# Placing edges for a graph layer: masks and values spread by ScalarE, one product per group, and a part of the layer norm's moments computed later

## The chip, the cores and the metric

The kernel runs on one core of a Trainium2 chip. Its metric is the time of one execution on the device, in microseconds, as the median over runs; lower is better.

## The reference

One transformer-like layer over N = 3125 nodes of width D = 256, with 50000 weighted edges:

```python
xn = _layernorm(x)
x = x + relu(segment_sum(edge_weight[:, None] * xn[dst], src, 3125) @ W_gnn)
      + linear_attention(xn; wq, wk, wv, wo, biases)
x = x + moe_ffn(_layernorm(x); gamma, beta, Wr, br, W1, b1, W2, b2)   # 8 experts, 2 per node
```

The graph term is the sum of gathered rows per target node. Since the product with `W_gnn` is linear, the kernel takes it first: it stores `table = xn @ W_gnn` and sums weighted rows of `table`.

## The kernel before

Nodes are cut into NT = 25 tiles of T = 125. Edges lie in SBUF as 128 partitions by J = 391 columns, and the columns fall into NW = 17 groups of COLS = 23.

The kernel has a front part and a main stage. **The front part** does two things. It norms each tile, multiplies it by `W_gnn` and stores it to `table`. And it places edges: for every tile and group of columns it finds the edges whose target lies in the tile, ranks them, and moves their fields to slots, so that the main stage can gather and sum 128 edges at a time. **The main stage** (from line 684 for GpSimd) gathers 450 blocks of table rows by `slot_col`, sums them with one-hot matrices, and computes attention, routing and the experts beside it. It starts when VectorE has written `slot_row`, `slot_w` and `slot_col` (L1159 to L1162) and raised `slots_set` (L1173); GpSimd, SyncE and VectorE wait for that.

Placing, step by step. VectorE makes `mask[:, t, j]` = 1 where edge j's target lies in tile t (L1079), and `seen`, its running sum within each group (L1084). It fills `vals`, six bf16 fields per edge: row, two halves of the source number, and the weight in three pieces (L1088 to L1096). It sums what overflows from group to group (`spilled`, `spill_at`, `spill_b`; L1100 to L1103). Then, per group w of 23 columns:

- TensorE: prefix matmuls that rank the edges in their tile over all partitions, in a first half (L840, L841) and a second (L840 to L846).
- VectorE: reduces of both halves (`rank_f`, `spot_f`), `key` (L1111 to L1120), the one-hot of the rank, `hot_lane` (L1126), and `fields` = mask x vals, one product for each of the six fields (L1135), over 600 elements: 24 columns (one of the next group, or the pad) by 25 tiles, in an order of pairs of columns, tile, column in the pair.
- TensorE: 23 + 8 matmuls that place the fields (L856, L859), called the placing matmuls. ScalarE copies the result (L752).

`fields` and `hot_lane` have two buffers. A tile's way is: ScalarE norms it in place (L732), TensorE transposes it (L869), ScalarE copies that to `xn_all` (L742), TensorE multiplies (L879), ScalarE copies to `g_out` (L748), SyncE stores it (L575). The PSUM tiles of this way have one buffer each. The norm needs the tile's mean and inverse deviation, which `moments` computes on VectorE: for tiles 0 to 4 ahead of the masks, for 5 to 24 between the masks and the scans. Tiles 5 to 24 come in one load of 2500 KB (`x_loaded[1]`), tiles 0 to 4 in an earlier one.

The order of all this is one hand-made table, `front()`. It gives each step a position; all engines walk the same sorted list, and each issues those steps that are its own. Steps of a group sit at 10w (first prefix), 10w+2 (second), 10w+4 (`hot`, `field`), 10w+15 (`place`). Tile t's steps `xturn` and `gee` sit at -30 + 4.5t and -27 + 4.5t. An engine does not pass a step that waits. In `front()`'s loops of the engines, `xturn` of ScalarE includes the norm of the tile.

When `front()` is through, SyncE fills `extra`, a table in DRAM for edges that find no slot, with zeros in eight transfers (L579), and waits for them before it goes on.

## Time and profile before

| what | us |
|---|---|
| median of 3 runs | 1137.12 |
| lowest, highest | 1136.21, 1140.66 |
| profiled execution, own time | 1139.93 |
| its span | 1138.0 |
| PE busy | 857.4 |
| DVE (VectorE) busy | 666.4 |
| POOL (GpSimd) busy | 621.7 |
| ACT (ScalarE) busy | 235.5 |

The mean granted clock of TensorE was 0.837 of full speed. In the profile PE is TensorE's matmuls, PEld its weight loads, DVE VectorE, ACT ScalarE, POOL GpSimd, SP SyncE, and SPq and the like the queue of an engine. Times in the views are in us from the start of the span. A row of the order of time reads: start, duration, engine, line, operation, output<-input, shapes, count; behind it in brackets the idle time before it and what ended that.

### The profile page before, as it was taken

How to read it: one execution, taken by the hardware profiler on the slowest of the kernel's cores; microseconds unless marked ns; L12 is line 12 of the kernel's file. 1: busy time of each engine (PE TensorE's matmuls, PEld its weight loads, DVE VectorE, ACT ScalarE, POOL GpSimd, SP SyncE). 2: the span in 40 equal slices, each digit the busy share in tenths (PEclk: the TensorE clock that was granted, in tenths of full speed). 3: DMA queues.
4: the chain of work that ended last, by engine and by line, in shares of the span. 5: the costliest groups of instructions: out<-in, count | busy, mean ns of one | idle time of the engine just before them, and what ended most of it. 6: DMA issues, size and time to landing. Idle time of an engine off the chain costs nothing.

```text
span 1138.0 us, 14896 instructions
## 1 busy us (share of the span) xinstructions
PE 857.4 (75%) x4316; PEld 658.0 (58%) x4316; DVE 666.4 (59%) x1845; ACT 235.5 (21%) x550; POOL 621.7 (55%) x571
## 2 busy tenths in 40 slices
PE   1227766449998577978887788887978887878995
PEld 1115555439997355856665556565756565656774
DVE  6598999946776586565536455464545455552221
ACT  1003310004543120012212111120201121212442
POOL 0000000047777666767777777777777777741332
PEclk9658987769999767579889879697978889878998
DMA  5201121056556733444445444444444454433232
GB/s 157 71 9 33 33 78 54 1 168 194 136 133 165 268 93 97 110 125 118 128 114 131 111 132 117 125 115 124 105 109 123 117 126 114 121 74 72 47 57 33
DMA packets 81313, 120.56 MB, mean 106 GB/s; under 512 B 16593, under 2 KB 62272, under 8 KB 81236
## 3 DMA queue, kind: packets, MB, share of 16 engines
q0 software_dynamic: 36064, 72.86, 26.6%
q1 hardware_dynamic: 40164, 40.53, 11.9%
q10 hardware_dynamic: 5008, 6.22, 1.8%
q8 instruction: 39, 0.64, 0.2%
q14 instruction: 38, 0.31, 0.1%
HBM read 90.96 MB, written 28.55 MB: 105 GB/s over the span
## 4 chain that ended last, share of the span: by engine, by line
PE 38%; DVE 19%; DMA 18%; issue 12%; POOL 10%; ACT 2%; ACTq 1%; SPq 1%; POOLq 1%; DVEq 0%
PE bank L899 11%; DMA rows<-table,slot_col 7%; POOL rows L690 7%; DMA out<-y,x_blk 5%; DVE fields L1135 4%; PE bank L912 4%; DMA x_in<-in_x 3%; POOL out L709 3%; DVE hot_lane L1126 2%; PE bank L909 2%; DVE seen L1084 2%; PE bank L1000 2%; DMA x<-base 2%; PE bank L1009 1%; PE bank L1021 1%
## 5 line engine op out<-in xcount | busy, mean ns | idle before, releaser
L690 POOL DMA_INDIRECT rows<-table,slot_col x450 | 463.0, 1029 | 386.5 <-DVEq L1173 236.1
L899 PE MATMUL bank<-rows,onehot 128*125 128x256 f32 x900 | 304.2, 447 | 89.1 <-DMA rows<-table,slot_col 88.7
L899 PEld LDWEIGHTS bank<-rows,onehot 128*125 128x125 f32 x900 | 172.4, 217 | 138.8 <-DMA rows<-table,slot_col 97.0
L709 POOL DMA_INDIRECT out<-y,x_blk x56 | 91.7, 1638 | 101.3 <-DMA out<-y,x_blk 55.4
L1383 DVE TENSOR_TENSOR h_l<-bank,h_h 128x512 fp32r<-128x512 f32 x56 | 38.7, 691 | 128.7 <-ACT h_h L816 128.6
L699 POOL DMA_INDIRECT routed<-z,to_row x50 | 64.5, 1290 | 23.0 <-issue 21.5
L1188 DVE TENSOR_TENSOR onehot<-lane_row,slot_row 128x750 f32<-128x750 f32 x75 | 70.3, 937 | 8.4 <-PE bank L899 5.3
L1021 PE MATMUL bank<-w2h,h_h 128*128 x224 | 72.4, 323 | 0.0
L1190 DVE TENSOR_TENSOR onehot<-onehot,slot_w 128x750 f32<-128x750 f32 x75 | 70.6, 941 | 2.6
L1135 DVE TENSOR_TENSOR fields<-mask,vals 128x600 bf16<-128x600 bf16 x102 | 70.8, 763 | 0.0
L856 PE MATMUL bank<-fields,hot_lane 128*128 128x150 bf16 x391 | 43.7, 286 | 33.4 <-issue 33.4
L1380 DVE TENSOR_TENSOR x_l<-bank,x_h 128x256 fp32r<-128x256 f32 x56 | 23.3, 417 | 75.3 <-ACT x_h L806 75.3
L1022 PE MATMUL bank<-w2l,h_h 128*128 x224 | 66.4, 296 | 0.0
L1023 PE MATMUL bank<-w2h,h_l 128*128 x224 | 66.3, 296 | 0.0
L856 PEld LDWEIGHTS bank<-fields,hot_lane 128*128 128x128 bf16 x391 | 40.8, 150 | 35.9 <-issue 35.6
L811 ACT ACTIVATE h<-bank 128x512 f32<-128x512 f32 x56 | 33.4, 597 | 131.2 <-PE bank L1002 131.2
L821 ACT ACTIVATE y<-bank,x_blk 128x256 f32<-128x256 f32 x56 | 26.5, 474 | 152.2 <-PE bank L1023 152.2
L1000 PE MATMUL bank<-w1h,x_h 128*128 x112 | 56.0, 500 | 0.0
L879 PE MATMUL bank<-wg_s,xn_all 128*125 128x256 f32 x100 | 35.1, 484 | 20.2 <-ACT xn_all L742 20.2
L1021 PEld LDWEIGHTS bank<-w2h,h_h 128*128 128x128 f32 x224 | 45.4, 202 | 7.6 <-issue 0.9
L1001 PE MATMUL bank<-w1l,x_h 128*128 x112 | 49.4, 441 | 0.0
L1002 PE MATMUL bank<-w1h,x_l 128*128 x112 | 49.3, 441 | 0.0
(243 smaller groups left out, 1512.9 us busy)
## 6 DMA issues: line engine op xcount, KB each, us to landing
x_blk<-routed SPq DMA_DIRECT2D x56, 129.0 KB, 2.8
rows<-table,slot_col POOLq DMA_INDIRECT x450, 3.0
w2l<-in_L_ffn_W SPq DMA_DIRECT2D x8, 512.0 KB, 10.7
w1l<-in_L_ffn_W ACTq DMA_DIRECT2D x8, 512.0 KB
table<-g_out SPq DMA_DIRECT2D x25, 125.0 KB
extra<-zeros SPq DMA_DIRECT2D x8, 390.6 KB
x_keep<-in_x SPq DMA_DIRECT2D x25, 125.0 KB
extra_in<-extra SPq DMA_DIRECT2D x25, 125.0 KB
```

The source lines that it names most:

```text
L690: pool.indirect_dma_start(rows[:, x_ % RING, :], None, table, bass.IndirectOffsetOnAxis(ap=slot_col[:, x_ // C, x_ % C:x_ % C + 1], axis=0))\
L699: pool.indirect_dma_start(routed, bass.IndirectOffsetOnAxis(ap=to_row[0:T, p % 2, b, k:k + 1], axis=0), z[0:T, p % 2, b, k, :], None).then ...
L709: pool.indirect_dma_start(out, bass.IndirectOffsetOnAxis(ap=x_blk[:, k % XBUF, D + 1:ROW].bitcast(I32), axis=0), y[:, k % YBUF, :], None, ...
L856: pe.matmul(place_p[w % 2].rearrange("p (f t) -> p f t", f=FIELDS), hot_lane[:, w % 2, :, j], fields[:, w % 2, :, j // 2, :, j % 2], start ...
L899: pe.matmul(agg[t % 2][0:T, :], onehot[:, (i * parts_of(0) + part) % 2, x_ % PER_PAIR % PART, :], rows[:, x_ % RING, :], start=c == 0, sto ...
L1000: pe.matmul(h_p, x_h[:, k % 2, c, :], high, start=False, stop=False)
L1021: pe.matmul(y_p, h_h[:, c, :], high, start=False, stop=False)
L1022: pe.matmul(y_p, h_h[:, c, :], low, start=False, stop=False)
L1023: m = pe.matmul(y_p, h_l[:, c, :], high, start=False, stop=c == HC - 1)
L1135: m = dve.tensor_tensor(fields[:, w % 2, f, :, :, :], mask[:, :, lo:lo + n].rearrange("p t (a u) -> p a t u", u=2), vals[:, f, lo:lo + n]. ...
L1188: s(dve.tensor_tensor(now, iota_row[:, :].unsqueeze(1).to_broadcast([P, hi - lo, T]), row_of.unsqueeze(2).to_broadcast([P, hi - lo, T]), A ...
L1190: dve.tensor_tensor(now, now, w_of.unsqueeze(2).to_broadcast([P, hi - lo, T]), ALU.mult).then_inc(onehot_set, 1)
```

## The change

Five things are changed.

1. ScalarE gets a step `spread` for each group w, at position 10w - 5. It copies the group's mask to `mask_pair` and the group's six fields of `vals`, each repeated for the 25 tiles, to `vals_pair`, in the order in which the product writes: seven copies of 600 elements. Both have one buffer, so the step waits for the product of the group before (`field_set`); the first waits for `vals` (`vals_set`).
2. VectorE's six products per group become one over 3600 elements, each operand dense, with the mask repeated for the six fields. It waits for the spreading (`spread_set`).
3. `moments(5, 25)` moves from ahead of the scans to behind `spill_b`, and stands right before the groups. The table gives the tiles other positions: tiles 0 to 4 at -40 + 4t, tiles 5 to 24 at 8 + 6.4(t - 5), `gee` 3 later.
4. VectorE's subtraction for `bias_rows` moves from behind the groups into group 5, ahead of its product.
5. For room in SBUF `over_w` and `below` share other tiles, `flag` is bf16, and `zeros` has 200 elements for 800, which the eight transfers to `extra` read four times over.

```diff
@@ front()
+        at.append((10 * w - 5, 4, "spread", w, 0))
     for t in range(NT):
-        at.append((-30 + 4.5 * t, 5, "xturn", t, 0))
-        at.append((-27 + 4.5 * t, 6, "gee", t, 0))
+        x_ = -40 + 4 * t if t < LN_SPLIT else 8 + 6.4 * (t - LN_SPLIT)
+        at.append((x_, 5, "xturn", t, 0))
+        at.append((x_ + 3, 6, "gee", t, 0))
@@ tiles
-            zeros = sb("zeros", [P, 800], F32, placing)
+            zeros = sb("zeros", [P, 200], F32, placing)
+            mask_pair = sb("mask_pair", [P, (COLS + 1) // 2, NT, 2], BF16, placing)
+            vals_pair = sb("vals_pair", [P, FIELDS, (COLS + 1) // 2, NT, 2], BF16, placing)
-            flag = sb("flag", [P, NW, COLS + SPILL], F32, placing)
+            flag = sb("flag", [P, NW, COLS + SPILL], BF16, placing)
@@ sync
-                sp.dma_start(extra.rearrange("(p a) n -> p (a n)", p=T)[:, k * w:(k + 1) * w], zeros[0:T, 0:w]).then_inc(zeros_out, 16)
+                sp.dma_start(extra.rearrange("(p a) n -> p (a n)", p=T)[:, k * w:(k + 1) * w].rearrange("p (r n) -> p r n", r=4), zeros[0:T, :].unsqueeze(1).to_broadcast([T, 4, w // 4])).then_inc(zeros_out, 16)
@@ scalar
+                if name == "spread":
+                    w = i
+                    lo, n = w * COLS, COLS + 1
+                    if not w:
+                        act.wait_ge(vals_set, 1)
+                    if w:
+                        act.wait_ge(field_set, w)
+                    act.activation(mask_pair[:, :, :, :], mask[:, :, lo:lo + n].rearrange("p t (a u) -> p a t u", u=2), ACT.Copy)
+                    for f in range(FIELDS):
+                        m = act.activation(vals_pair[:, f, :, :, :],
+                                           vals[:, f, lo:lo + n].rearrange("p (a u) -> p a u", u=2).unsqueeze(2).to_broadcast([P, n // 2, NT, 2]), ACT.Copy)
+                    m.then_inc(spread_set, 1)
@@ vector
-            moments(LN_SPLIT, NT, 1)
...
-            s(dve.tensor_tensor(vals[:, 5, 0:J], rest[:, :], vals[:, 4, 0:J], ALU.subtract))
+            dve.tensor_tensor(vals[:, 5, 0:J], rest[:, :], vals[:, 4, 0:J], ALU.subtract).then_inc(vals_set, 1)
...
             dve.tensor_scalar(spill_b[:, :, :], spill_at[:, :, :], float(2 * P), None, ALU.min).then_inc(spill_set, 1)
+            moments(LN_SPLIT, NT, 1)
...
+                if name == "field" and i == 5:
+                    dve.wait_ge(bias_split, 1)
+                    dve.tensor_tensor(bias_rows[P // 4:, :], bias_in[P // 4:, :], bias_rows[P // 4:, :].bitcast(F32), ALU.subtract).then_inc(bias_split, 1)
                 if name == "field":
...
-                    for f in range(FIELDS):
-                        m = dve.tensor_tensor(fields[:, w % 2, f, :, :, :], mask[:, :, lo:lo + n].rearrange("p t (a u) -> p a t u", u=2),
-                                              vals[:, f, lo:lo + n].rearrange("p (a u) -> p a u", u=2).unsqueeze(2).to_broadcast([P, n // 2, NT, 2]),
-                                              ALU.mult)
-                    m.then_inc(field_set, 1)
+                    dve.wait_ge(spread_set, w + 1)
+                    dve.tensor_tensor(fields[:, w % 2, :, :, :, :].rearrange("p f a t u -> p f (a t u)"),
+                                      mask_pair[:, :, :, :].rearrange("p a t u -> p (a t u)").unsqueeze(1).to_broadcast([P, FIELDS, (COLS + 1) * NT]),
+                                      vals_pair[:, :, :, :, :].rearrange("p f a t u -> p f (a t u)"), ALU.mult).then_inc(field_set, 1)
```

ScalarE's queue from its copy of group 1's places to its copy of group 2's, before:

```order
L752 ACTIVATE places<-bank 128x150 [waits placed]
L755 ACTIVATE bias_rows<-bias_in 40x768 [waits small_in]
L748 ACTIVATE g_out<-bank 125x256 [waits g_stored0,g_mm]
L732 ACTIVATE x_in<-x_in,rs 125x256 [waits x_ready]
L742 ACTIVATE xn_all<-bank 128x2x125 [waits xn_turned]
L748 ACTIVATE g_out<-bank 125x256 [waits g_stored1,g_mm]
L732 ACTIVATE x_in<-x_in,rs 125x256 [waits x_ready]
L742 ACTIVATE xn_all<-bank 128x2x125 [waits xn_turned]
L752 ACTIVATE places<-bank 128x150 [waits placed]
```

The same stretch now:

```order
L769 ACTIVATE places<-bank 128x150 [waits placed]
L772 ACTIVATE bias_rows<-bias_in 40x768 [waits small_in]
L761 ACTIVATE mask_pair<-mask 128x600 [waits field_set]
L763 ACTIVATE vals_pair<-vals 128x600 x6
L737 ACTIVATE x_in<-x_in,rs 125x256 [waits x_ready]
L747 ACTIVATE xn_all<-bank 128x2x125 [waits xn_turned]
L753 ACTIVATE g_out<-bank 125x256 [waits g_stored0,g_mm]
L737 ACTIVATE x_in<-x_in,rs 125x256 [waits x_ready]
L747 ACTIVATE xn_all<-bank 128x2x125 [waits xn_turned]
L769 ACTIVATE places<-bank 128x150 [waits placed]
```

The seven copies of group 3's spreading stand ahead of the norm of tile 8 (`x_in<-x_in,rs`), and the first of them waits for VectorE's product of group 2.

TensorE's queue around the prefix matmuls of group 3 now, from the transposes of tile 8 to the last of the second half:

```order
L886 MATMUL bank<-ident,x_in 128x125 [waits xn_t_set,x_normed]
L886 MATMUL bank<-ident,x_in 128x125
L857 MATMUL bank<-seen,ones_b 128x275 [waits half_ranked]
L858 MATMUL bank<-mask,below_b 128x275
L896 MATMUL bank<-wg_s,xn_all 125x256 [waits g_copied,xn_t_set]
L896 MATMUL bank<-wg_s,xn_all 125x256
L857 MATMUL bank<-seen,ones_b 128x300 [waits half_ranked]
L858 MATMUL bank<-mask,below_b 128x300
L862 MATMUL bank<-mask,big_b 128x200
L863 MATMUL bank<-spill_b,ident_b 128x200
```

The same ten rows stood around group 3 before, with tile 13 for tile 8. What has changed is what `x_normed` stands behind on ScalarE. Of groups 1 to 13 each now has the transposes of one or two tiles between the placing matmuls before it and the second half of its prefix.

VectorE's queue now, from the last of `vals` to the first reduce of group 0:

```order
L1112 TENSOR_TENSOR vals<-rest,vals 128x391 [waits dve_step]
L1116 TENSOR_SCALAR spilled<-bank 128x425 [waits counted]
L1118 TENSOR_TENSOR spill_at<-spill_at,spilled 128x25 [waits dve_step] x16
L1119 TENSOR_SCALAR spill_b<-spill_at 128x425 [waits dve_step]
L1073 BN_STATS stat<-x_in 125x6 [waits x_loaded1]
L1073 BN_STATS stat<-x_in 125x6 x19
L1076 BN_AGGR mv<-stat 125x2 [waits dve_step]
L1076 BN_AGGR mv<-stat 125x2 x19
...
L1128 TENSOR_REDUCE rank_f<-bank 128x11 [waits prefix_mm]
```

The moments (`BN_STATS` and what follows) stood ahead of the 25 scans, and the wait for `x_loaded1` with them.

## Rows read from the trace of the kernel before

**Rows 1.** The page's slices: VectorE's busy tenths, 40 slices of 28.4 us.

```profile
DVE  6598999946776586565536455464545455552221
```

**Rows 2.** The chain of waits, 50 to 240 us: start, duration, what.

```profile
53.01 21.59 DVE seen L1084 x25
...
222.61 2.31 DVE hot_lane L1126
...
228.54 3.04 PE bank L856 x23
...
239.35 1.15 POOL rows L690
```

**Rows 3.** Order of time, VectorE, 20 to 84 us.

```profile
23.32 4.37 DVE L1079 TENSOR_SCALAR mask<-tile_b 128x391 bf16<-128x391 bf16 x25
42.13 6.63 DVE L1056 BATCH_NORM_STATS2 stat<-x_in 125x6 f32<-125x256 f32 x20 [14.44 <-DMA x_in<-in_x]
...
82.77 0.43 DVE L1111 TENSOR_REDUCE rank_f<-bank 128x11 f32<-128x275 f32 x1
```

**Rows 4.** Order of time, VectorE, one even group, and the products of an odd one.

```profile
136.52 1.04 DVE L1111 TENSOR_REDUCE rank_f<-bank 128x11 f32<-128x275 f32 x2
...
138.61 2.29 DVE L1126 TENSOR_TENSOR hot_lane<-lane_of,key 128x3968 bf16<-128x3968 bf16 x1
140.82 3.75 DVE L1135 TENSOR_TENSOR fields<-mask,vals 128x600 bf16<-128x600 bf16 x6
...
148.77 4.71 DVE L1135 TENSOR_TENSOR fields<-mask,vals 128x600 bf16<-128x600 bf16 x6
```

**Rows 5.** The chain of waits, one tile's way: start, duration, what.

```profile
123.67 0.49 ACT x_in L732
124.21 0.45 PE bank L869 x2
124.68 0.39 ACT xn_all L742
125.11 1.14 PE bank L879 x4
126.28 0.38 ACT g_out L748
```

**Rows 6.** ScalarE: copies of 512 elements (groups by form), then four of 1024 (order of time).

```profile
L796 ACT ACTIVATE z<-z 125x512 f32<-125x512 f32 x12 | 7.5, 622 | 0.0
...
402.98 3.88 ACT L785 ACTIVATE w1h<-w1l 128x1024 fp32r<-128x1024 f32 x4
```

**Rows 7.** Order of time, TensorE: low level, then second prefix at low and at full level.

```profile
86.13 0.68 PE L869 MATMUL bank<-ident,x_in 125*128 125x125 f32 x2 [0.96 <-ACT x_in L732]
87.28 2.07 PE L879 MATMUL bank<-wg_s,xn_all 128*125 128x256 f32 x4 [0.47 <-ACT xn_all L742]
...
90.78 0.46 PE L840 MATMUL bank<-seen,ones_b 128*128 128x300 bf16 x1
...
91.45 0.37 PE L846 MATMUL bank<-spill_b,ident_b 128*128 128x200 bf16 x1
...
110.42 0.31 PE L840 MATMUL bank<-seen,ones_b 128*128 128x300 bf16 x1
...
110.79 0.25 PE L846 MATMUL bank<-spill_b,ident_b 128*128 128x200 bf16 x1
```

**Rows 8.** Stretches: us, busy of PE, PEld, DVE, ACT, POOL, granted clock, DMA share, GB/s.

```profile
80.00:90.00 10.00, 5.47 (x14) 3.07 (x14) 8.89 (x25) 1.87 (x5) 0.00 (x0) 0.50 0.05 17
100.00:150.00 50.00, 38.73 (x299) 30.32 (x296) 45.32 (x75) 17.78 (x44) 0.00 (x0) 0.98 0.11 33
160.00:230.00 70.00, 39.47 (x302) 35.64 (x303) 66.72 (x110) 2.37 (x8) 0.00 (x0) 0.70 0.11 42
```

**Rows 9.** SyncE's queue at the zero fill, and the stretch that follows.

```profile
154.09 12.10 SPq L579 DMA_DIRECT2D extra<-zeros  x8
...
158.00:184.00 26.00, 15.33 (x111) 13.44 (x111) 24.81 (x42) 0.89 (x3) 0.00 (x0) 0.68 0.30 118
```

More of the change, by code:

```diff
@@ L278, in build @@
         key = sb("key", [P, NW, COLS + SPILL], BF16, early)
-        over_w = sb("over_w", [P, J], F32, early)
         col_now = sb("col_now", [P, 1], I32, early)
@@ L294, in build @@
             tile_f = sb("tile_f", [P, J], F32, placing)
+            over_w = tile_f
             rest = sb("rest", [P, J], F32, placing)
@@ L300, in build @@
             big_b = sb("big_b", [P, P], BF16, placing)
-            below = sb("below", [P, P], F32, placing)
+            below = rest[:, 0:P]
             below_b = sb("below_b", [P, P], BF16, placing)
@@ L430, in build @@
         g_stored = [sem(f"g_stored{i}") for i in range(2)]
+        vals_set, spread_set = sem("vals_set"), sem("spread_set")
         (mask_set, seen_set, spill_set, counted, prefix_mm, half_ranked, hot_set, field_set, placed, place_taken) = map(sem, (
@@ L1127, in _ @@
                                       ALU.is_equal).then_inc(hot_set, 1)
+                if name == "field" and i == 5:
+                    dve.wait_ge(bias_split, 1)
+                    dve.tensor_tensor(bias_rows[P // 4:, :], bias_in[P // 4:, :], bias_rows[P // 4:, :].bitcast(F32), ALU.subtract).then_inc(bias_split, 1)
                 if name == "field":
                     w = i
-                    lo, n = w * COLS, COLS
                     if w >= 2:
                         dve.wait_ge(placed, w - 1)
-                    n = COLS + 1
-                    for f in range(FIELDS):
-                        m = dve.tensor_tensor(fields[:, w % 2, f, :, :, :], mask[:, :, lo:lo + n].rearrange("p t (a u) -> p a t u", u=2),
-                                              vals[:, f, lo:lo + n].rearrange("p (a u) -> p a u", u=2).unsqueeze(2).to_broadcast([P, n // 2, NT, 2]),
-                                              ALU.mult)
-                    m.then_inc(field_set, 1)
-            dve.wait_ge(bias_split, 1)
-            dve.tensor_tensor(bias_rows[P // 4:, :], bias_in[P // 4:, :], bias_rows[P // 4:, :].bitcast(F32), ALU.subtract).then_inc(bias_split, 1)
+                    dve.wait_ge(spread_set, w + 1)
+                    dve.tensor_tensor(fields[:, w % 2, :, :, :, :].rearrange("p f a t u -> p f (a t u)"),
+                                      mask_pair[:, :, :, :].rearrange("p a t u -> p (a t u)").unsqueeze(1).to_broadcast([P, FIELDS, (COLS + 1) * NT]),
+                                      vals_pair[:, :, :, :, :].rearrange("p f a t u -> p f (a t u)"), ALU.mult).then_inc(field_set, 1)
             s(dve.tensor_scalar(flag[:, :, :], key[:, :, :], float(P), None, ALU.is_ge))
```

## The prediction

> **What bounds the kernel now.** I read the page's slices first. VectorE is busy 60% to 100% of most slices up to about 230 us, and about half of the time after that [rows 1]. The chain of waits says which of this counts. From the scans at 53.0 us it stays mostly on VectorE until its last one-hot product at 222.6 us, goes over TensorE's last placing matmuls at 228.5 us, and the first gather of the main stage follows at 239.4 us [rows 2]. Everything later hangs on that gather, so what the front part of the kernel loses or wins is lost or won one for one. The change touches nothing behind it.
>
> VectorE's order of time before the groups [rows 3]: the masks end at 27.7 us (23.32 + 4.37). Then it sits idle 14.44 us for the load of tiles 5 to 24. The moments run from 42.13 to 53.0 [rows 2], the scans and the rest until 82.8, when group 0 begins. A group on VectorE [rows 4]: 2.09 us from its first reduce to the one-hot product (136.52 to 138.61), 2.21 us for that product, 3.75 us for the six products of `fields` of an even group, 4.71 for those of an odd one. With the waits for TensorE in the early groups, the 17 groups take 145.7 us, from 82.77 to 228.5.
>
> The third thing to see is how a tile travels [rows 5]: ScalarE norms (0.49), TensorE turns (0.45), ScalarE copies (0.39), TensorE multiplies (1.14), ScalarE copies out (0.38). Each step waits for the one before, some 3.0 us a tile. Every engine works its queue in order.
>
> **The change, part by part.**
>
> *Moments behind the scans.* The scans no longer wait for the load. They start at 27.7, and 25.3 us of idle time and moments disappear ahead of them. The moments (10.8 us) come back behind `spill_b`, at 82.8 - 25.3 = 57.5 us, when the load has long landed. Group 0 begins at 68.3 us. **Gain 14.4 us.** The smaller memset of `zeros` lies in idle time, price nothing.
>
> *One product for six.* 3600 dense bf16 elements. The nearest row is the one-hot product, 3968 bf16 elements with one operand spread, 2.29 us, 2.21 from start to start [rows 4]; scaled, 2.1 us. The other bound is the rate of the six old products, 3.75 to 4.7 us for the same elements. I take 2.1, since the operands are dense. On VectorE alone that saves 1.6 to 2.6 us a group.
>
> *The spreading on ScalarE.* Seven copies of 600 elements a group, with one buffer for all groups. Four copies of 1024 elements in a row took 3.88 us, 0.97 each; one of 512 took 0.62 alone, so about 0.5 in a row [rows 6]. Between them 600 elements cost 0.60, and seven 4.2 us. Bounds: 3.6 (the rate of the 512) and 7 x 0.78 = 5.5, if pairs with gaps slow ScalarE as they slowed the odd groups of VectorE.
>
> The Trainium skill, "ScalarE: Activation LUTs", section "Rules for kernel authors", speaks against this place: simple elementwise work belongs on VectorE, up to about 3 times faster in bf16 for one source. Here VectorE's 391-element compares took 4.37/25 = 0.175 us, 0.45 ns an element [rows 3], against 1.0 ns for the copies above. So the trace agrees, with 2.2 for 3. With the seven copies on VectorE at that rate (1.9 us) a group would be 2.09 + 2.21 + 1.9 + 2.1 = 8.3 us, 17 of them 141 us, and the kernel some 18 us faster, where I forecast the opposite.
>
> *Where the wait lands.* This is the step that decides. The spreading of group w waits for the product of w-1, since that reads the buffer. Behind it on ScalarE's queue stands the norm of the next tile. TensorE's queue holds that tile's transposes ahead of the second half of the prefix matmuls of group w, in each of groups 1 to 13, since a tile comes every 6.4 positions and the stretch from spreading to second prefix is 7 long. VectorE can't finish its ranks without those. So the three engines stand in one ring: product, spreading, norm, transposes, prefix, reduces, one-hot, product. Nothing of VectorE's work (but the first reduce) lies beside the spreading.
>
> A round, at full TensorE clock: spreading 4.2; a g_out copy that stands between 0.3, norm 0.5; transposes 0.45; second prefix 0.62 (110.42 to 111.04 [rows 7]); reduces and keys 1.6 (2.09 less the first reduce); one-hot 2.2; product 2.1; five handovers of 0.04. Sum **12.2 us**, and 0.3 more where the first prefix stands there too (6, 13). In groups 1, 3, 5, 7, 8, 10 and 12 the tile's own matmul comes ahead of the prefix as well: plus 0.39 + 1.14 and two handovers, less the g_out copy, **13.5 us**. So 7 x 13.5 + 6 x 12.3 = 168.3 us for the 13 groups with tiles. Group 0 takes 6.7 (2.4 + 2.2 + 2.1; its spreading is done at about 57.5). Groups 14 to 16 have no tiles; there spreading and product, 4.2 + 0.1 + 2.1 = 6.4, equal VectorE's own 2.09 + 2.2 + 2.1: 19.3 for three. `bias_rows` (0.95) moves into group 5, on the path; behind the groups it saved nothing, as TensorE's 31 matmuls (228.5 to 232.4) covered it. Sum 6.7 + 168.3 + 19.3 + 0.95 = **195.3 us**.
>
> *TensorE's clock.* From 100 to 150 us the granted clock was 0.98 with TensorE busy 77%; from 160 to 230 it was 0.70 with 56% [rows 8]. In a round TensorE would be busy 2.6 (placing) + 0.9 + 1.5 x 1.6, some 6 of 13 us, so I take 0.70, which is 60% of the time at the low level. From 80 to 90 us it was at the low of its two levels, 0.50, that is 1.2 GHz for 2.4 [rows 8]. There transposes take 0.68, the tile's matmul 2.07, the second prefix 1.04 (90.78 to 91.82) [rows 7]: 1.6 more for a round of the long kind, 0.7 for the short kind, 15.3 in all, and 60% of that is **9.2 us**. Bounds 0 and 15.3.
>
> *The sum.* Group 0 starts at 68.3; 68.3 + 195.3 + 9.2 = 272.8 for the last product's end, against 228.5. The way from there to the first gather stays 10 us. **+44.3 us.**
>
> *Zero fill.* Its eight transfers read 200 zeros four times over in place of 800, so pieces a quarter as long. SP issues them behind the last table store, at 154.1, and they moved at 118 GB/s until 184, 31 us behind the last g_out copy [rows 9]. That copy now comes at about 249, so the fill ends at 280 to 284, and the first gather starts at about 283. SP's loads of `x_keep`, W2 and its q stores stand behind it: 0 to 4 us, cover gone. I take 0.
>
> The profiled execution took 1139.9 us (span 1138.0), 2.8 above the median of 1137.1. So 1184.2 for it, and **1181 us** for the median.
>
> **The rivals.** *Slower still (0.06):* gaps of pairs cost ScalarE 5.5 us for the spreading, or the product runs at the old rate (3.75 at least). 13 to 16 groups x 1.3 to 1.6 us is 17 to 26 us: about 1203. For it: the odd `fields` rows. Against: the one-hot product.
>
> *Faster (0.05):* the ring does not close, because the prefix matmuls of group w are through by the time the product of w-1 ends. Then VectorE's 4.3 us lie beside the spreading and ScalarE's queue is the bound: 4.2 + 0.3 + 1.54 tiles x 3.0 + 0.1 = 9.2 us a group, 13 x 9.2 + 6.7 + 19.3 + 0.95 = 146.5, last product at 214.8, 13.7 us earlier: 1123. It decides at 10.25 us a group ((228.5 - 68.3 - 27) / 13), below which the kernel is faster. For it: only that VectorE's saving and the wait removed are real. Against: the order of the two queues.
>
> *No change (0.03):* rounds of 10 to 10.7 us, so that the 14.4 are just eaten, 1137. It needs the ring and far cheaper steps than any row.
>
> **How the numbers follow.** 0.86 for the forecast: 1172 at full clock throughout to 1187 at the low one, plus 0 to 4 for the fill, less 8 for spreading at 3.6. The range 1160 to 1203 takes these and the cheaper part of the slower rival. A measurement of this kernel tells 0.5% (5.7 us) from no change. Slower 0.92 (0.86 + 0.06), same 0.03, faster 0.05.
>
> **What would show it.** Group 0's first reduce at about 68 us. Spreading: 119 ScalarE copies of about 0.6 to 0.69 us. One product of 2.1 to 2.3 us a group. In groups 1 to 13 VectorE idle some 6 to 8 us, nearly all ahead of the rank reduces and put down to TensorE, and hardly any ahead of the product; TensorE idle for the norm of ScalarE. Groups 12 to 14 us apart, the last three 6.4. The first gather near 283 us, and the stage behind it as long as before (898 us). It is wrong if groups with tiles are under 10.3 us apart, or if the time from the first gather to the end moves by more than 5 us.

## The result and the profile after

| | before | after |
|---|---|---|
| median of 4 runs, us | 1136.66 | 1188.96 |
| lowest, highest | 1135.69, 1140.66 | 1187.22, 1193.76 |
| profiled execution, its span | 1139.93, 1138.0 | 1187.22, 1185.3 |
| VectorE, ScalarE busy | 666.4, 235.5 | 629.0, 308.5 |
| first gather of the main stage at | 239.35 | 286.57 |

The changed kernel is slower, at 1.046 times the time before (95% interval 1.0419 to 1.0501). VectorE has 37 us less to do, and the kernel takes 52 us more.

The page's slices after, for the three engines of the front part (40 slices of 29.6 us):

```profile
PE   2224445564899956688897868787878878887995
DVE  6964444475477668675653526454544546452221
ACT  1225444451255312001221201121111111122442
```

In the fourth to eighth slice VectorE stood at 8, 9, 9, 9, 9 tenths [rows 1]; it stands at 4 in each now. ScalarE stands at 5 and 4 there, TensorE at 4 and 5. In these slices none of the three engines is busy for much more than half of the time. So the front part waits, each engine for another.

Order of time on VectorE, from the masks to the first product and the first round after it (start, duration, engine, line, what; in brackets idle time ahead and who ended it):

```profile
22.91 4.36 DVE L1096 TENSOR_SCALAR mask<-tile_b 128x391 bf16<-128x391 bf16 x25
27.31 21.68 DVE L1100 TENSOR_TENSOR_SCAN seen<-first_not,mask 128x391 bf16<-128x391 bf16 x25
...
57.02 6.62 DVE L1073 BATCH_NORM_STATS2 stat<-x_in 125x6 f32<-125x256 f32 x20
...
67.80 1.05 DVE L1128 TENSOR_REDUCE rank_f<-bank 128x11 f32<-128x275 f32 x2
...
69.89 2.29 DVE L1143 TENSOR_TENSOR hot_lane<-lane_of,key 128x3968 bf16<-128x3968 bf16 x1
72.10 2.03 DVE L1153 TENSOR_TENSOR fields<-mask_pair,vals_pair 128x3600 bf16<-128x3600 bf16 x1
80.32 0.44 DVE L1128 TENSOR_REDUCE rank_f<-bank 128x11 f32<-128x275 f32 x1 [6.19 <-PE bank L858]
82.98 0.47 DVE L1128 TENSOR_REDUCE rank_f<-bank 128x12 f32<-128x300 f32 x1 [2.22 <-PE bank L863]
```

The scans follow the masks with no gap, the 14.44 us of [rows 3] are gone, and group 0 begins at 67.8 for 82.77. From there the time is lost again: in the next round VectorE idles 8.4 us ahead of its rank reduces.

The chain of waits after, one round from product to product (start, duration, what):

```profile
198.20 2.04 DVE fields L1153
200.26 0.73 ACT mask_pair L761
200.99 3.55 ACT vals_pair L763 x6
204.54 0.50 ACT x_in L737
...
205.09 0.68 PE bank L886 x2
...
206.24 2.07 PE bank L896 x4
208.31 0.25 PE bank L857
...
209.09 0.47 DVE rank_f L1128
...
212.82 2.04 DVE fields L1153
```

This is the ring of the prediction: product, spreading (4.28), norm, transposes, ScalarE's copy of them, the tile's multiplication, second prefix, ranks, one-hot, product, 14.6 us in all. Between engines a step starts 0.02 to 0.05 us behind the end of the one before. Before, the chain of this stretch lay on VectorE nearly alone [rows 2].

Groups of instructions from 60 to 280 us after (busy us, mean ns, and idle time just ahead with its releasers):

```profile
L763 ACT ACTIVATE vals_pair<-vals 128x600 bf16<-128x600 bf16 x96 | 58.3, 687 | 0.0
...
L1153 DVE TENSOR_TENSOR fields<-mask_pair,vals_pair 128x3600 bf16<-128x3600 bf16 x17 | 34.5, 2028 | 0.7 <-ACT vals_pair L763 0.7
...
L1128 DVE TENSOR_REDUCE rank_f<-bank 128x11 f32<-128x275 f32 (+1 forms) x34 | 15.5, 456 | 100.6 <-PE bank L858 63.8 <-PE bank L863 36.1
...
L761 ACT ACTIVATE mask_pair<-mask 128x600 bf16<-128x600 bf16 x16 | 13.1, 817 | 40.9 <-DVE fields L1153 40.9
```

Read the last column. VectorE waits 100.6 us for TensorE and 0.7 us for the spreading that the change put in its way. Whoever looks only for idle time ahead of the product would call the spreading nearly free. ScalarE in turn waits 40.9 us for that product.

From one-hot to one-hot, groups 0 to 13 are 14.6, 12.4, 14.9, 12.4, 15.1, 14.0, 15.3, 14.8, 12.6, 14.6, 12.6, 15.0 and 13.0 us apart, the last three steps 6.3, 6.5 and 6.7. The first thirteen make 181.3 us. The main stage starts 47.2 us later than before and takes 898.7 us (1185.3 - 286.57), before 898.65. Nothing behind the front part has changed.

### The profile page after: what moved, and what is told of

Read it like the earlier page. It is cut to its first block, busy times and chain, and to the rows that moved or that the text cites. A ratio compares the mean times of both kernels' runs of the same rounds, so it can differ in the third digit from the quotient of the medians.

```text
span 1185.3 us, 14943 instructions
## 1 busy us (share of the span) xinstructions
PE 859.8 (73%) x4316; PEld 657.6 (55%) x4316; DVE 629.0 (53%) x1760; ACT 308.5 (26%) x669; POOL 623.1 (53%) x571
## 4 chain that ended last, share of the span: by engine, by line
PE 36%; DMA 16%; DVE 16%; issue 14%; POOL 10%; ACT 7%; ACTq 1%; POOLq 0%; DVEq 0%; SPq 0%
PE bank L916 10%; DMA rows<-table,slot_col 7%; POOL rows L695 7%; DMA out<-y,x_blk 5%; ACT vals_pair L763 5%; PE bank L929 3%; DVE fields L1153 3%; POOL out L714 3%; DVE seen L1100 2%; DMA x<-base 2%; PE bank L926 2%; PE bank L1017 2%; PE bank L1038 1%; PE bank L896 1%; PE bank L1026 1%
## 5 line engine op out<-in xcount | busy, mean ns | idle before, releaser
L916 PEld LDWEIGHTS bank<-rows,onehot 128*125 128x125 f32 x900 | 169.5, 214 | 146.1 <-DMA rows<-table,slot_col 111.1
L886 PE MATMUL bank<-ident,x_in 125*128 125x125 f32 x50 | 15.2, 402 | 119.8 <-ACT x_in L737 119.8
L886 PEld LDWEIGHTS bank<-ident,x_in 125*128 125x128 f32 x50 | 7.5, 193 | 126.2 <-ACT x_in L737 104.9
L1128 DVE TENSOR_REDUCE rank_f<-bank 128x11 f32<-128x275 f32 (+1 forms) x34 | 15.5, 456 | 100.6 <-PE bank L858 63.8
L763 ACT ACTIVATE vals_pair<-vals 128x600 bf16<-128x600 bf16 x102 | 62.0, 686 | 0.0
L896 PE MATMUL bank<-wg_s,xn_all 128*125 128x256 f32 x100 | 43.9, 585 | 15.6 <-ACT xn_all L747 15.5
L833 ACT ACTIVATE h_h<-bank 128x512 fp32r<-128x512 f32 x56 | 33.4, 596 | 60.3 <-PE bank L1026 60.3
```

What stands on the lines that cost most here:

```text
L763: m = act.activation(vals_pair[:, f, :, :, :], vals[:, f, lo:lo + n].rearrange("p (a u) -> p a u", u=2).unsqueeze(2).to_broadcast([P, n // ...
L896: m = pe.matmul(g_p[0:T, :], xn_all[:, k, t * T:(t + 1) * T], wg_s[:, k, :], start=k == 0, stop=k == KD - 1)
L916: pe.matmul(agg[t % 2][0:T, :], onehot[:, (i * parts_of(0) + part) % 2, x_ % PER_PAIR % PART, :], rows[:, x_ % RING, :], start=c == 0, sto ...
```

## The experiments

Unless said otherwise an edit is against the changed kernel. The groups' distances are starts of `hot_lane`. Every ratio is to the kernel before, measured beside it on the same chip. The experiments fall into three series, each on a chip of its own. The median of the kernel before was 1140.7 us in the first (moments_alone, moments_back, spread_short, tiles_and_place), 1138.8 in the second (warm, fill_early, spread_on_gpsimd, tiles3_fill_early) and 1138.3 in the third (the other four). So a difference between two medians of different series is good to some 4 us only; the ratios hold better.

### Either half of the change without the other

**moments_alone** is the kernel before with the moments moved and the new positions of the tiles, nothing else:

```diff
-            moments(LN_SPLIT, NT, 1)
...
             dve.tensor_scalar(spill_b[:, :, :], spill_at[:, :, :], float(2 * P), None, ALU.min).then_inc(spill_set, 1)
+            moments(LN_SPLIT, NT, 1)
...
-        at.append((-30 + 4.5 * t, 5, "xturn", t, 0))
-        at.append((-27 + 4.5 * t, 6, "gee", t, 0))
+        x_ = -40 + 4 * t if t < LN_SPLIT else 8 + 6.4 * (t - LN_SPLIT)
+        at.append((x_, 5, "xturn", t, 0))
+        at.append((x_ + 3, 6, "gee", t, 0))
```

> The kernel before with two parts of the change alone: the moments of tiles 5 to 24 behind spill_b, and the tiles' new positions; six products on VectorE, no spreading. Ring theory: group 0 begins at 67.8 us as in the changed kernel, a group is again VectorE's own 7.9 or 8.9 us, since nothing of ScalarE waits for VectorE, and the last product ends at 209 to 212 us for 228.5: 17 to 20 us faster than before, about 1118. Rival (the later tile positions cost time by themselves, by a slower TensorE clock or stalls in its queue): less than 10 us faster, or slower than before.

Measured: 1121.17 us (1119.12 to 1123.23), ratio 0.9839 (0.9791 to 0.9888). Run again in the third series, **moments_alone_2** gave 1121.94, ratio 0.9867 (0.9825 to 0.9909).

> The kernel moments_alone again, beside four_of_six on the same chip: 1119 to 1123 us, to tell which of the two versions is the faster.

Groups come 7.9 and 9.0 us apart by turns, from the first to the last (once 8.6). GpSimd's order of time shows the main stage starting 16.5 us sooner than before:

```profile
222.87 1.15 POOL L691 DMA_INDIRECT rows<-table,slot_col  x1 [219.59 <-DVEq L1174]
```

So one half of the change is a gain of 1.3% to 1.6%. The tiles stand at the same positions as in the changed kernel, with a tile ahead of nearly every second prefix, and do no harm by themselves: it takes the spreading to close the ring.

**moments_back** puts `moments(LN_SPLIT, NT, 1)` back ahead of the scans and keeps the rest.

```diff
+            moments(LN_SPLIT, NT, 1)
             with nc.allow_low_precision(reason="counts up to 23 are whole numbers that bf16 holds"):
...
-            moments(LN_SPLIT, NT, 1)
```

> The changed kernel with its moments again between masks and scans; spreading, product and positions as changed. Ring theory: the 14.4 us come back as a wait for the load, the groups take the same 207 us, so 14 us slower than the changed kernel, about 1203. Rival (tiles 5 to 24 normed late are what slows the groups, as ScalarE and TensorE stand idle for them at first): under 8 us slower or not at all.

Measured: 1204.82 us (1198.47 to 1207.35), ratio 1.0561 (1.0499 to 1.0623). The distances are nearly the same (14.8, 12.4, 14.9, 12.4, ..., 182.4 us over the 13 for 181.3), and the first gather is at 299.63, 13.1 us later. The two halves add up nearly: 60.3 us later than before with the one, 16.5 sooner with the other, make 43.8, where the whole change has 47.2.

### How much of the spreading is paid

**spread_short** leaves out part of the computation: from group 1 on only the mask and the first of the six fields are copied, the product reads old values for the other five.

```diff
-                    for f in range(FIELDS):
+                    for f in range(1 if w else FIELDS):
```

> The changed kernel, but from group 1 on ScalarE spreads the mask and only the first of six fields, two copies for seven (the other five fields keep group 0's values, so weights and source numbers in the slots are not the edges' own). The waits and the orders of the queues stay. Ring theory: the five copies left out, 5 x 0.59 = 2.9 us, stand wholly on the path of groups 1 to 13, 38 us in all, and of the last three hardly: about 1150. Rival (the spreading lies beside VectorE's ranks and one-hots, and TensorE's low clock is what makes the groups long): under 12 us faster than the changed kernel.

Measured: 1153.68 us (1149.3 to 1157.59), ratio 1.011 (1.0075 to 1.0145). Groups 0 to 13 are 11.8, 9.5, 12.1, 8.9, 12.3 ... us apart, the first gather is at 246.16, 40.4 us sooner. Five copies of 0.59 us less, 2.95 us a round in 13 rounds, are 38.4, and the 13 rounds make 142.4 us for 181.3, 38.9 less: the copies stand on the path with their full length. (The span behind the gather is 10 us longer here, with other numbers in the slots.)

### The tile between spreading and prefix

Two kernels give the tiles other places in the table, two in each of groups 0 to 6 and one in groups 7 to 12, behind the second prefix and ahead of the next spreading. The first also moves the placing matmuls ahead of that spreading.

```diff
@@ tiles_and_place
-        at.append((10 * w + 15, 4, "place", w, 0))
+        at.append((10 * w + 12.1, 4, "place", w, 0))
@@ tiles_and_place, tiles_behind_prefix
-        x_ = -40 + 4 * t if t < LN_SPLIT else 8 + 6.4 * (t - LN_SPLIT)
+        i = t - LN_SPLIT
+        x_ = -40 + 4 * t if i < 0 else 10 * (i // 2) + (2.2, 3.2)[i % 2] if i < 14 else 10 * (i - 7) + 2.2
...
-        at.append((x_ + 3, 6, "gee", t, 0))
+        at.append((x_ + (0.4 if i >= 0 else 3), 6, "gee", t, 0))
```

> The changed kernel with other positions only: tiles 5 to 24 behind the second prefix of a group (two tiles in each of groups 0 to 6, one in 7 to 12), and the placing matmuls of group w ahead of them (10w + 12.1 for 10w + 15). All work and all waits stay. Ring theory: no transposes stand between spreading and prefix, so the spreading lies beside VectorE's ranks; groups with two tiles take 10 to 11.5 us, with one 7.4 to 8, without 6.4, and the last product ends at 207 to 218 us for 275: 57 to 68 us faster than the changed kernel, about 1121 to 1132, faster than before. Rival (the spreading itself or its single buffer is the cost, whatever the order): groups stay at 12 us and more, within 15 us of the changed kernel.

Measured: 1132.44 us (1126.23 to 1136.83), ratio 0.9923 (0.9896 to 0.9949), first gather at 230.91. New positions for the tiles and the placing matmuls, and no instruction more or less, bring back all of the 52 us that the change cost: the kernel is 0.8% faster than before, and the first gather comes 55.7 us sooner than in the changed kernel. Spreading and product are as dear as they were (0.69 us a copy, 2.03). In group 12 ScalarE now spreads from 185.76 to 190.0, and VectorE's order of time shows the one-hot beside it and the product right behind:

```profile
188.28 2.29 DVE L1144 TENSOR_TENSOR hot_lane<-lane_of,key 128x3968 bf16<-128x3968 bf16 x1
190.49 2.03 DVE L1154 TENSOR_TENSOR fields<-mask_pair,vals_pair 128x3600 bf16<-128x3600 bf16 x1
```

> The tiles stand where tiles_and_place puts them, and the placing matmuls stay at 10w + 15. My theory (the ring closes through the tile's transposes) says that the ring is open now, but that TensorE's placing matmuls of the group before stand behind the second multiplication of a tile and keep ScalarE's copy of the places, and with it the next spreading, waiting: 9.7 to 11 us a group with a tile, last product at 253 to 256, some 20 us faster than the changed kernel, 1165 to 1174 us. If the place of the tiles alone were the cause, it would be as fast as tiles_and_place, 1132. If the place of the placing matmuls alone were, it would stay at 1189.

Measured: 1176.89 us (1175.74 to 1182.39), ratio 1.0365 (1.0324 to 1.0405). The direction is as expected, the size is not: groups 1 to 6 are 15 to 16.4 us apart and groups 7 to 12 10.8 to 12.1, where I had 9.7 to 11. Its chain of waits in a stretch with one tile a group:

```profile
221.11 0.50 ACT x_in L738
...
221.65 0.69 PE bank L887 x2
...
222.37 0.39 ACT xn_all L748
...
222.80 2.07 PE bank L897 x4
224.87 2.87 PE bank L874 x23
227.75 0.74 PE bank L877 x8
...
228.51 0.30 ACT places L770
228.81 0.62 ACT mask_pair L762
229.43 3.55 ACT vals_pair L764 x6
```

It is another ring, with VectorE not in it at all: spreading, norm, transposes, multiplication (L897), the placing matmuls of the group before (L874, L877), the copy of the places, the next spreading. The transposes and the multiplication run at the low clock level (0.69 and 2.07 [rows 7]), which my 9.7 to 11 did not hold. Nor did it hold a second tile: in groups 1 to 6 the second tile's way stands in the ring too, 4.2 us (148.18 to 152.35 in this run's chain). Its first gather is at 277.79. So of the 55.7 us that the new order brings there, 8.8 come with the tiles' place alone, and the rest only with the placing matmuls ahead of the spreading as well. The placing matmuls were not moved without the tiles, so what they bring alone is open.

### TensorE's clock

The ring's steps on TensorE run after a pause. Order of time on TensorE in the round shown above:

```profile
205.09 0.68 PE L886 MATMUL bank<-ident,x_in 125*128 125x125 f32 x2 [5.49 <-ACT x_in L737]
...
209.27 0.43 PE L886 MATMUL bank<-ident,x_in 125*128 125x125 f32 x2 [0.21 <-ACT x_in L737]
209.54 2.07 PE L873 MATMUL bank<-fields,hot_lane 128*128 128x150 bf16 x23
```

The transposes behind 5.49 us of idle time take 0.68, the low level, and so does the multiplication behind them (2.07 in the chain above); the transposes behind 0.21, with TensorE busy since 205.09, take 0.43, the full level. In all 13 rounds the leading transposes took 0.68, behind 5.5 to 8.2 us of idle time (in the first behind 21 us). Two kernels put filler matmuls of 256 columns, read by nobody, ahead of these transposes:

```diff
+            lead = (5, 7, 8, 10, 11, 13, 14, 16, 18, 19, 21, 22, 24)
...
+                    if t in lead:
+                        pe.wait_ge(xn_t_set, t)
+                        for _ in range(28):
+                            pe.matmul(bank[:, 5, D:2 * D], ones_b[:, :], mask[:, 0, 0:D], start=True, stop=True, skip_group_check=True)
                     pe.wait_ge(x_normed, t + 1)
```

> The changed kernel with 28 matmuls more of 256 columns (ones by mask, into columns of a PSUM bank that nobody reads) ahead of the transposes that each of groups 1 to 13 waits for: TensorE works there instead of idling 5.6 to 6.3 us for the norm. Theory (the 13 rounds meet TensorE at its low level, 1.2 GHz, each time, 0.68 for 0.45, 2.07 for 1.14, 1.04 for 0.62, because it idled ahead of them): the granted clock between 70 and 250 us rises from 0.73 to over 0.9, those rows fall to their quick values, and the kernel gets 10 to 16 us faster than the changed kernel, about 1175. Rival (the low level has another cause, or the added matmuls run past the norm at the low level, 28 x 0.21 = 6 us): no gain, or up to 10 us slower.

**warm** (28 fillers): 1184.91 us (1178.28 to 1187.42), ratio 1.0428 (1.0373 to 1.0483), first gather 4.8 us sooner. Less than expected, and not to be told from the changed kernel by the time alone. The fillers took 3.2 us and left 2.6 to 5.2 us idle (16.6 in the first round); six of the 13 leading transposes took 0.43 or 0.44.

> 48 filler matmuls ahead of the leading transposes for the 28 of warm, some 5.5 us of TensorE's idle time of 5.6 to 8.2 us. If the low clock comes from the idle time just ahead of the transposes, the 2.6 to 3.3 us that were left in warm go down to 0.3 to 1, nearly all leading transposes take 0.43 us for 0.68 and the tile's multiplications 1.1 for 2.07: 12 to 15 us faster than the changed kernel, 1174 to 1177. If the clock follows something else (the mean load over a longer time, or what the filler itself draws), it stays at the 5 us of warm or gets worse, 1184 or more; a filler that runs into the norm costs up to 1 us a round.

**warm_longer** (48 fillers): 1178.33 us (1172.79 to 1187.73), ratio 1.0365 (1.0295 to 1.0435). The first gather is at 275.83, 10.7 us sooner, and the 13 rounds make 170.9 us for 181.3. Order of time on its TensorE, the same round, and below it the windows (us, busy of PE, PEld, DVE, ACT, POOL, granted clock, DMA share, GB/s) of the changed kernel and of this one:

```profile
191.06 5.40 PE L886 MATMUL bank<-mask,ones_b 128*128 128x256 bf16 x48
198.20 0.43 PE L891 MATMUL bank<-ident,x_in 125*128 125x125 f32 x2 [1.73 <-ACT x_in L737]
...
199.10 1.29 PE L901 MATMUL bank<-wg_s,xn_all 128*125 128x256 f32 x4
200.18 0.46 PE L858 MATMUL bank<-seen,ones_b 128*128 128x300 bf16 x1
```

```profile
100.00:240.00 140.00, 74.22 (x473) 58.00 (x471) 58.96 (x81) 66.53 (x129) 0.00 (x0) 0.72 0.05 14
```

```profile
100.00:240.00 140.00, 117.30 (x997) 98.83 (x995) 61.99 (x85) 71.41 (x138) 0.00 (x0) 0.98 0.05 16
```

Twelve of the 13 leading transposes now take 0.43 or 0.44, the tile's multiplication 1.29 for 2.07, and the second prefix still 0.46. TensorE does more work, and nobody reads it, and the main stage still starts 10.7 us sooner. The medians say the same, 10.6 us less, but the intervals of the two ratios just meet, so the trace is the stronger witness. The 10.7 us are what the low level cost at least: the second prefix of this round still ran at it.

### The zero fill

**fill_early** issues the eight transfers behind the store of tile 4, early in the front part:

```diff
                     sp.dma_start(in_tile(table, t), g_out[0:T, t % 2, :]).then_inc(g_stored[t % 2], 16)
-            sp.wait_ge(zeros_set, 1)
-            for k in range(8):
...
+                    if t == LN_SPLIT - 1:
+                        sp.wait_ge(zeros_set, 1)
+                        for k in range(8):
+                            w = N * D // T // 8
+                            sp.dma_start(extra.rearrange("(p a) n -> p (a n)", p=T)[:, k * w:(k + 1) * w].rearrange("p (r n) -> p r n", r=4), zeros[0:T, :].unsqueeze(1).to_broadcast([T, 4, w // 4])).then_inc(zeros_out, 16)
```

> The changed kernel with the eight zero transfers issued behind the table store of tile 4 and not behind that of tile 24. Theory (the fill is hidden where it stands: SyncE reaches its loads 3.6 us late and the first rows take 13.5 us for 9.5 to land, but the main stage is as long as before, 898.7 us): within 4 us of the changed kernel, and the early stores are not late enough to hold ScalarE. Rival (the later fill, 37 us at 99 GB/s in pieces a quarter as long, costs what it collides with): 4 to 10 us faster.

Measured: 1188.67 us (1186.84 to 1194.56), ratio 1.0471 (1.0413 to 1.053), the same as the changed kernel. In that one SyncE is free 3.3 us behind the first gather, and it cost nothing. In four_of_six, below, it does.

### The spreading on another engine

**spread_on_gpsimd** moves the seven copies, with their waits, to GpSimd, which stands idle there (busy 0.00 in the windows above):

```diff
@@ pool
+            for name, i, half in front_plan:
+                if name == "spread":
...
+                    pool.tensor_copy(mask_pair[:, :, :, :], mask[:, :, lo:lo + n].rearrange("p t (a u) -> p a t u", u=2))
+                    for f in range(FIELDS):
+                        m = pool.tensor_copy(vals_pair[:, f, :, :, :],
...
@@ scalar
-                if name == "spread":
...
```

> The changed kernel with the seven copies of a group on GpSimd, which has nothing else to do until the first gather; positions and waits as changed. Ring theory: ScalarE's queue no longer holds the norm behind the spreading, so VectorE waits for the product's operands and for nothing of TensorE; a group is the larger of 6.4 us and seven GpSimd copies plus 2.2. GpSimd's copy has no row here: at ScalarE's 0.6 us it is 6.4 a group and about 1085 us; at 1.5 us, 12.7 a group and about 1190. The place of VectorE's idle time tells the theories apart: ahead of the product now, where it was ahead of the rank reduces. Rival (any engine's spreading stands in the ring): the idle time stays ahead of the reduces.

Measured: 1132.32 us (1125.47 to 1138.62), ratio 0.9945 (0.9912 to 0.9977). Its groups of instructions, 90 to 200 us:

```profile
L693 POOL COPY vals_pair<-vals 128x600 bf16<-128x600 bf16 x73 | 74.2, 1063 | 0.0
L1144 DVE TENSOR_TENSOR hot_lane<-lane_of,key 128x3968 bf16<-128x3968 bf16 x13 | 35.3, 2718 | 0.4
...
L1154 DVE TENSOR_TENSOR fields<-mask_pair,vals_pair 128x3600 bf16<-128x3600 bf16 x13 | 26.4, 2033 | 11.7 <-POOL vals_pair L693 11.7
...
L1129 DVE TENSOR_REDUCE rank_f<-bank 128x11 f32<-128x275 f32 (+1 forms) x24 | 10.9, 453 | 1.7
```

A copy costs 1.06 us there for 0.69, seven in a row 6.6 us for 4.3, and yet the kernel is 57 us faster than with ScalarE. GpSimd's queue has no norm behind the spreading, so the ring is open. What bounds it now is spreading plus product, 8.3 to 9.5 us a group, but for the first (7.1) and one of 10.2. VectorE's idle time has moved to where the spreading shows itself: 11.7 us ahead of the product, 1.7 ahead of the reduces.

### Versions that might be best

**tiles3_fill_early** has two tiles in groups 0 to 2 and one in 3 to 16 (`i < 6`, `i - 3` in the table above), the placing matmuls at 10w + 12.1 and the early fill.

> The changed kernel with the positions of the run tiles_and_place, but two tiles in groups 0 to 2 and one in each of groups 3 to 16, and the zero fill behind the store of tile 4. Ring theory: a group with one tile took 6.9 to 8.1 us there and one with two 8.9 to 13.3, so four groups fewer with two give back 3 to 4 us each less what four more with one cost (1 us): the last product ends 8 to 12 us earlier than in tiles_and_place (219 us), and the last table store, now in the last group, holds the first gather by 2 to 3 us: 1121 to 1128. Rival (the last tile's store and the fill's place decide): no faster than tiles_and_place.

Measured: 1125.07 us (1119.55 to 1127.65), ratio 0.9893 (0.9854 to 0.9931), groups 6.9 to 9.0 us apart from the fourth on, first gather at 220.64.

**four_of_six** has the same order without the early fill. ScalarE spreads the mask and four fields, VectorE makes the other two products in the old way while it would wait:

```diff
@@ scalar
-                    for f in range(FIELDS):
+                    for f in range(4):
@@ vector
+                    lo, n = w * COLS, COLS + 1
+                    for f in range(4, FIELDS):
+                        dve.tensor_tensor(fields[:, w % 2, f, :, :, :], mask[:, :, lo:lo + n].rearrange("p t (a u) -> p a t u", u=2),
+                                          vals[:, f, lo:lo + n].rearrange("p (a u) -> p a u", u=2).unsqueeze(2).to_broadcast([P, n // 2, NT, 2]),
+                                          ALU.mult)
                     dve.wait_ge(spread_set, w + 1)
...
```

The dense product behind that wait then covers the four spread fields.

> ScalarE spreads the mask and four of the six fields, VectorE makes the other two products in the old way ahead of its wait, and then one dense product over 2400 elements. Tiles in groups 0 to 16, two in the first three, placing matmuls at 10w + 12.1. VectorE's own work in a group is 2.09 + 2.2 + 2 x 0.625 + 1.4 = 6.9 us, of which 5.5 lie beside the spreading; the spreading is 5 copies, 3.0 us, for 4.3. If the ring through ScalarE is what holds the last products back in tiles3_fill_early (7.1 to 8.8 us a group), groups come down to 7.0 to 7.7, last one-hot product at 197 to 203, and the kernel to 1113 to 1121 us. If VectorE's own work does, it gets slower by 17 x 0.5 us: 1130 or more.

Measured: 1135.98 us (1131.76 to 1141.49), ratio 0.9981 (0.996 to 1.0003). The front part did better than expected: groups 6.8 to 7.2 us apart from the seventh on, last one-hot at 193.67. The kernel did not. The page's slices of GpSimd, SyncE's order of time and rows of GpSimd, VectorE and TensorE from the first of the main stage say why:

```profile
POOL 0000000434777665777777777777777777741332
```

```profile
198.34 30.43 SPq L585 DMA_DIRECT2D extra<-zeros  x8
242.03 0.31 SPq L595 DMA_DIRECT2D x_keep<-in_x  x1
```

```profile
209.61 1.16 POOL L696 DMA_INDIRECT rows<-table,slot_col  x1 [206.33 <-DVEq L1194]
...
262.02 0.42 DVE L1243 SCALAR_TENSOR_TENSOR q_out<-q_exp,q_pos 128x250 f32<-128x250 f32 x1 [30.76 <-DMA q_dram<-q_out]
...
262.83 1.23 PE L936 MATMUL bank<-v_one,k_map 125*128 125x129 f32 x4 [27.57 <-DVE k_map L1245]
```

The gathers start at 209.61, 13.3 us sooner than in moments_alone. But the last table store comes late, the fill behind it is issued from 198, and SyncE waits for it until 242.0. The `x_keep` loads behind that wait come 32 us after the first gather, and behind them stand W2 and the stores of `q_out`. VectorE waits 30.76 us for such a store, and TensorE 27.57 us for VectorE. The stage behind the first gather takes 924.5 us (1134.1 - 209.61) for 894.3 in moments_alone. With the early fill I would expect about 209.6 + 897 + 2 = 1109 us, an estimate from the stage of tiles3_fill_early (1117.6 - 220.64 = 897). It wasn't run. The best kernel measured is moments_alone; tiles3_fill_early is not told from it.

## Why the prediction was right, and where a term was off

The forecast was 1181 us, and 1184.2 for the profiled execution. Measured were 1188.96 and 1187.22. Point by point:

- **Moments behind the scans.** Group 0 at 68.3 forecast, 67.8 measured. moments_back gave 13.1 us for the 14.4, of which 12.2 ahead of group 0; its wait for the load was 12.51 us for the 14.44 of [rows 3].
- **One product.** 2.1 forecast, 2.03 measured in all 17 groups. The rate of the six old products was the wrong bound, the one-hot's the right one.
- **The spreading.** 4.2 forecast, 4.3 measured (0.73 + 3.55 in the round shown); spread_short shows it paid in full. The mask's copy took 0.73 and 0.88 by turns in the rounds, on either side of the upper bound of 0.78, the six of the values 0.59 each in a row.
- **Where the wait lands.** The ring is there step by step in the chain. It opens when another queue spreads, and the time falls by 57 us with all the copies still made. It falls by as much when the tiles and the placing matmuls are moved out from between spreading and second prefix. With the tiles alone moved it falls by 12 us only, as a second ring, which I had not foreseen in the prediction, takes over. The rival "faster" (1123) described a kernel whose prefix is through in time; tiles3_fill_early at 1125 is about that kernel.
- **The rounds.** 168.3 + 0.95 us forecast from the one-hot of group 0 to that of group 13 at full clock, 181.3 measured. The long kind came at 14.6 to 15.3 us for 13.5, the short kind at 12.4 to 13.0 for 12.3 (14.0 with `bias_rows`). warm_longer, mostly at the full level, has 170.9. The last three: 19.3 forecast, 19.5 measured.
- **TensorE's clock: the mis-sized term.** I took the mean granted clock, 0.70, as a share of low-level time and charged 60% of 15.3 us, 9.2. The mean was forecast well (0.72 measured). What failed is that I spread it evenly. The low level sat on the steps of the ring, which come behind a pause: all leading transposes took 0.68, and the seven multiplications in the ring 2.07. The full level fell mostly on what is not in the ring: the placing matmuls took 2.05 to 2.3 us in the long rounds, though 2.4 to 3.0 in the short ones. Against the forecast's own terms the rounds cost 181.3 - 169.25 = 12.0 us, and warm_longer got 10.4 of that back in the rounds. Not all 12.0 need be the clock: the mask's copy cost some 2 us more over the rounds than its term, product and keys some 2 us less, by two rounds of the chain. So the clock's price lay between the 9.2 I took and the upper bound of 15.3, some 2.8 us above my term.
- **From the last product to the first gather.** I wrote 10 us. From the placing matmuls' start it is 10.8 before (228.54 to 239.35 [rows 2]), so I read it too short, which costs nothing in a difference; after it is 11.4 (275.2 to 286.57), 0.6 us that I did not forecast.
- **Zero fill.** 280 to 284 forecast, SyncE free at 289.9; the pieces, a quarter as long, moved at some 99 GB/s, not at the 118 of [rows 9]. It stayed hidden, as fill_early shows. I was right to fear it, since in four_of_six it costs the whole gain.
- **Behind the front part.** 898 us forecast, 898.7 measured.

The terms nearly add up to the profiled execution: 44.3 us forecast, plus 2.8 (clock), 0.6 (way to the gather) and 0.2 (last three groups), less 0.5 (group 0), is 47.4, and 47.3 were measured. The median lies 8 us above the forecast: 3.0 from these terms, 0.4 from rounding 1181.4 down, and 4.5 from how the two profiled executions lie, that of before 2.8 us above the median I started from, that of after 1.7 below its own.

The Trainium skill, "ScalarE: Activation LUTs", section "Rules for kernel authors", says that simple elementwise work belongs on VectorE, which is up to about 3 times faster in bf16 for one source. The trace agrees on the direction: a copy of 600 elements in a row took 0.59 us here, 0.99 ns an element, against 0.45 for VectorE's compares [rows 3]. But the runs show that the rate alone was not what made the kernel slower. GpSimd's copies are dearer still, 6.6 us for seven against 4.3, and that kernel is 57 us faster. The copies on VectorE, 8.3 us a group by the prediction's sum, weren't run.

Left open: a second buffer for `mask_pair` and `vals_pair`, which would let the spreading of group w start a product earlier. It wasn't tried.

## What to carry to other kernels

When work goes from a busy engine to an idle one, do not ask whether the idle one has time; ask what stands behind the new step in its queue, and who waits for that. Here the new step waited for the last step of the round before, and a step needed by the middle of this round stood behind it: and so one dense product for six turned into a ring of three engines. A place in a hand-made order can be worth more than the work that is moved.

Idle time shows up at the victim, not at the cause. Measure each half of a combined change alone; one half here was a gain of 1.5%. And charge the clock of TensorE by step, from rows of such a step behind such a pause, not by the mean of the stretch.

## What the runs showed of the hardware

VectorE's operations on SBUF took longer beside GpSimd's copies. In spread_on_gpsimd, order of time on VectorE:

```profile
122.98 0.74 DVE L1136 TENSOR_SCALAR key<-rank_f 128x23 bf16<-128x23 f32 x1
123.75 0.57 DVE L1137 SCALAR_TENSOR_TENSOR spot_f<-spot_f,key 128x8 f32<-128x8 f32 x1
124.36 0.60 DVE L1138 SCALAR_TENSOR_TENSOR key<-key,spot_f 128x8 bf16<-128x8 bf16 x1
125.00 2.71 DVE L1144 TENSOR_TENSOR hot_lane<-lane_of,key 128x3968 bf16<-128x3968 bf16 x1
```

The small operations on `key` took 0.57 to 0.74 us, 0.17 to 0.18 in the changed kernel, and the one-hot 2.71 for 2.29. The reduces, which read PSUM, did not change (0.35 for `spot_f`), nor did the product (2.03), beside which GpSimd waits. This group lost 1.8 us by it. The Trainium skill, "SBUF — State Buffer", section "SBUF: two separate sides", says that GpSimd and VectorE share one pair of ports; a VectorE operation with two SBUF inputs, or in one of its two-port modes, takes the pair for its whole length, and so does GpSimd's, so that the other engine blocks until it is done. The trace agrees for the three operations here that have two SBUF inputs: each is delayed by 0.40 to 0.43 us, less than one copy of 1.06 us, and the long one-hot by no more than the short ones. The first operation has one input and is delayed by 0.56; in which mode it ran, the trace does not say.

TensorE was at the low level of its clock behind idle times of 5.5 us and more in every round of the changed kernel. In warm, behind 2.6 to 3.5 us, it was there in some rounds and not in others. In warm_longer, behind 0.8 to 3.1 us, it was at the full level in all rounds but the first (14.9 us idle). How it decides can't be told from these runs.
